# A two-layer decoder on one core: the first layer's two halves, one after the other, against both halves in one instruction stream with the next block's first half laid between the experts' products of the block before

**Profiler page.** The page is one execution under the profiler, slowest core; times in us unless marked ns, Lnnn a source line. Parts: engine busy times, 40 slices in busy tenths (PEclk is TensorE's granted clock), DMA queues, the critical chain, the costliest instruction groups (busy, mean ns, idle before and its releaser), DMA issues. The chain is left out here.

```text
span 3226.7 us, 32677 instructions
## 1 busy us (share of the span) xinstructions
PE 2833.9 (88%) x10001; PEld 1271.9 (39%) x10002; DVE 1366.5 (42%) x2154; ACT 738.0 (23%) x1526; POOL 737.7 (23%) x789
## 2 busy tenths in 40 slices
PE   3979898797989779798978979897799989999987
PEld 1144334314443431344343234434344445555543
DVE  1931366394136529413563841455331022222227
ACT  1120235212022531202253120235310011111122
POOL 1710211071021108102110801211006012222236
PEclk9879997887999788799988879998899999999998
DMA  9000000400000040000003000000234046656536
GB/s 322 1 26 0 0 1 1 125 1 26 0 1 1 1 125 0 27 0 0 1 1 110 15 27 0 1 1 1 97 133 190 0 129 200 190 185 192 163 113 196
DMA packets 150780, 209.92 MB, mean 65 GB/s; under 512 B 11328, under 2 KB 97344, under 8 KB 150656
## 3 DMA queue, kind: packets, MB, share of 16 engines
q1 hardware_dynamic: 125056, 124.40, 12.1%
q0 software_dynamic: 25600, 83.91, 7.7%
HBM read 202.90 MB, written 79.69 MB: 88 GB/s over the span
## 5 line engine op out<-in xcount | busy, mean ns | idle before, releaser
L267 POOL TENSOR_TENSOR u<-xpT,dbc 128x512 f32<-128x512 f32 x224 | 276.4, 1264 | 529.3 <-ACT dbc L252 514.6
L298 DVE TENSOR_TENSOR_SCAN h<-ps,u 128x512 f32<-128x512 f32 x256 | 291.7, 1201 | 29.8 <-POOL u L267 18.3
L1640 PE MATMUL ps_expert<-w_gu,rowsT 128*128 x768 | 272.5, 499 | 16.5 <-DMA w_dn<-in_w_down 16.4
L210 PE MATMUL ps<-h,ones_at 128*32 128x512 f32 x512 | 225.3, 733 | 9.4 <-DVE h L298 3.4
L568 PE MATMUL ps<-w_qkv,x_rowsT 128*128 128x512 f32 x384 | 180.6, 628 | 5.8 <-PEq L1184 5.8
L1660 PE MATMUL ps_expert<-w_dn,hT_exp 96*128 x384 | 181.2, 593 | 0.6 <-DVE hT_exp L1699 0.6
L1640 PEld LDWEIGHTS ps_expert<-w_gu,rowsT 128*128 128x128 f32 x768 | 141.1, 194 | 99.7 <-issue 24.8
L754 DVE TENSOR_TENSOR sq<-sq 128x1024 f32<-128x1024 f32 (+3 forms) x128 | 105.6, 835 | 135.9 <-POOL sq L701 135.9
L1004 DVE TENSOR_REDUCE nmx<-ps 128x2 f32<-128x256 f32 (+3 forms) x128 | 105.5, 824 | 102.7 <-PE ps L839 101.5
L934 ACT ACTIVATE pr<-ps,nmx 128x128 f32<-128x128 f32 (+3 forms) x256 | 120.7, 522 | 119.3 <-DVE nmx L1004 119.3
L692 POOL TENSOR_TENSOR sq<-sq,r_rows 128x1024 f32<-128x1024 f32 x16 | 37.5, 2346 | 478.7 <-DVE r_rows L719 478.7
(11 more groups left out here) (256 smaller groups left out, 4537.7 us busy)
## 6 DMA issues: line engine op xcount, KB each, us to landing
w_gu<-in_w_gate SPq DMA_DIRECT2D x96, 384.0 KB
w_gu<-in_w_up SPq DMA_DIRECT2D x96, 384.0 KB
w_dn<-in_w_down SPq DMA_DIRECT2D x96, 384.0 KB
expert_rows<-zeros SPq DMA_DIRECT2D x4, 6144.0 KB, 25.7
rows<-expert_rows POOLq DMA_DIRECT2D x96, 256.0 KB, 3.1
expert_out<-y_exp POOLq DMA_DIRECT2D x96, 256.0 KB, 2.4
x_inT<-in_xT SPq DMA_DIRECT2D x5, 1024.0 KB, 6.5
x_rows<-in_x SPq DMA_DIRECT2D x4, 1024.0 KB, 6.5
```

Source lines behind the costliest of these rows:

```text
L210: nc.tensor.matmul(st.ps[c * 32:(c + 1) * 32, 4, :], st.ones_at[:, 32 - s:64 - s], h[:, i % RING, :], start=(s == 0), stop=(s == STATE - 1 ...
L267: nc.gpsimd.tensor_tensor(u[:, i % RING, :], xpT[:, c, :], dbc[:, s % 2, :], ALU.mult).then_inc(sem["product"], 1)
L298: nc.vector.tensor_tensor_scan(h[:, i % RING, :], decay_ps[:, c, s:s + 1].to_broadcast([P, S]), u[:, i % RING, :], 0.0, ALU.mult, ALU.add) ...
L1640: last = nc.tensor.matmul(ps[:, 2 + p, 0:2 * INNER], rowsT[:, p, k, :], w_gu[:, bass.ds(at, 1), k, :].rearrange("p a n -> p (a n)"), start ...
```

**Old kernel.**

| what | us |
|---|---|
| time, median of 3 (3225.05 to 3227.95) | 3225.49 |
| the profiled execution, its time / its span | 3228.23 / 3226.7 |
| first input projection of block 0 (L183) starts | 46.8 |
| last input projection product (block 3) starts | 1770.4 |
| first score product of block 0 (L469) starts, last of block 3 | 214.7, 1931.5 |
| window 47 to 176, first recurrence: PE / DVE / ACT / POOL busy | 121.92 / 90.27 / 18.25 / 69.13 |
| window 214 to 338, first experts' pass: PE / DVE / ACT / POOL busy | 121.79 / 20.25 / 11.22 / 13.21 |
| PE of the 96 expert tiles waited for DMA of w_down | 16.4 |

**Task.**

```python
# layer 0, recurrence
x_proj = x @ proj_in_w.T + proj_in_b
delta = jax.nn.softplus(x_proj @ B_w.T)
h = h * sigA + x_t[:, :, None] * d_t[:, None, :]          # for each t
y_t = h.sum(axis=1) @ C_w.T + D_param * x_t
y = y @ proj_out_w.T + proj_out_b                          # then y + x, residual, norm
...
# layer 0, similarity
kv = k_v @ W_k.T + b_k
out = jnp.einsum('bij,bjd->bid', p, kv)
sim = jnp.einsum('bid,bjd->bij', out, kv) * scale          # norm of rows, softmax
...
# layer 0, two experts
h0 = gelu(x @ W0a.T + b0a);  out0 = h0 @ W0b.T + b0b
h1 = relu(x @ W1a.T + b1a);  out1 = h1 @ W1b.T + b1b
out0 * mask0 + out1 * (1.0 - mask0)
```

**Modification.** The loop's first three passes are taken out of it. A new function runs them for the four blocks in one block of instructions without barriers. Each engine's instructions come from two generators, one for recurrence and similarity (the mix), one for the two experts; each yields a planned time ahead of a piece, and `weave` puts the pieces into the engine's queue in the order of these times. The mix of block b is planned at 200 b, its experts at 200 (b + 1). The experts' products are planned evenly over the 200. The four strips of one state are now summed in four products back to back, with eight scanned tiles in place of four. The experts run one after the other (relu, now on ScalarE, then gelu), and use banks 4 to 7, the mix banks 0 to 3. The layer's output goes to memory (x3, x3T) and is loaded again in the loop over the two attention passes, whose weights are loaded between the two layers behind a barrier. The first layer's weights are loaded in groups, each waited for where it is first used. Apart from this, the 32 experts' weights lie in memory in the order of the tiles and come in two transfers for each expert in place of three.

```diff
+def weave(*streams):
+
+
+    waiting = [[next(s), n, s] for n, s in enumerate(streams)]
+    while waiting:
+        first = min(waiting, key=lambda w: w[:2])
+        following = next(first[2], None)
+        if following is None:
+            waiting.remove(first)
+        else:
+            first[0] = following
+
+def joined(parts):
+    for part in parts:
+        for time in part:
+            yield time
...
+PERIOD = 200.0
+
+
+class MixPlan:
+
+    xp = staticmethod(lambda c: 4.7 * c)
+    z = 18.8
+    kv = 22.3
+    soft = 22.2
+    delta = 26.0
+    scan = staticmethod(lambda i: 30.5 + 1.53 * i)
+    spread = staticmethod(lambda s: 27.0 + s if s < 2 else MixPlan.scan(KC * (s - 1)) + 0.4)
+    total = staticmethod(lambda s: MixPlan.scan(KC * s + KC - 1) + 1.5)
+    sums = 129.0
+    y = staticmethod(lambda c: 129.5 + 1.2 * c)
+    out = staticmethod(lambda k, j: 134.0 + 4.0 * k + j)
+    row = staticmethod(lambda j: 150.0 + 1.5 * j)
+    mix = 159.0
+    similar = staticmethod(lambda j: 164.0 + j)
+    affine = staticmethod(lambda j: 172.0 + 2 * j)
+    final = staticmethod(lambda j: 184.0 + 2 * j)
...
+HRING = 8
+def mix_tensor(nc, st, sem, pe, b):
+
+    X, XT, base, nth = st.x[b % 2], st.xT[b % 2], PERIOD * b, mix_nth
+    A, M = st.mixing, MixPlan
+    for c in range(KC):
+        for k in range(KC):
+            yield base + M.xp(c) + 0.9 * k
+            if c == 0 and k == 0:
+                pe.wait_ge(sem["xT_loaded"], nth("xT_loaded", b, 16))
+                if b == 0:
+                    pe.wait_ge(st.loaded["first"], 16 * st.loads["first"])
+            if k == 0 and b:
+                pe.wait_ge(sem["xt_ready"], nth("xt_ready", b - 1, NT + c + 1))
+            last = nc.tensor.matmul(st.ps[:, c, :], st.w_in[:, k, c * P:(c + 1) * P], st.xT_in[:, k, :],
+                                    start=(k == 0), stop=(k == KC - 1))
+        last.then_inc(sem["xp_psum"], 1)
...
+    yield base + M.spread(0)
+    spread(0)
+    yield base + M.spread(1)
+    spread(1)
+    for s in range(STATE):
+        if s + 2 < STATE and s:
+            yield base + M.spread(s + 1)
+            spread(s + 1)
+        if s == STATE - 2:
+            yield base + M.spread(s + 1)
+            spread(s + 1)
+        yield base + M.total(s)
+        if s == 0:
+            pe.wait_ge(sem["kv_ready"], nth("kv_ready", b, 1))
+        pe.wait_ge(sem["scanned"], nth("scanned", b, KC * (s + 1)))
+        for c in range(KC):
+            last = nc.tensor.matmul(st.ps[c * 32:(c + 1) * 32, 3, :], st.ones_at[:, 32 - s:64 - s],
+                                    A.h[:, (s * KC + c) % HRING, :], start=(s == 0), stop=(s == STATE - 1),
+                                    tile_position=(0, c * 32))
+        last.then_inc(sem["summed"], 1)
...
+def mix_vector(nc, st, sem, dve, b):
+
+    X, base, nth = st.x[b % 2], PERIOD * b, mix_nth
+    A, M = st.mixing, MixPlan
...
+    for i in range(STATE * KC):
+        s, c = i // KC, i % KC
+        yield base + M.scan(i)
+        if i + 1 < STATE * KC and by_vector(i + 1):
+            own_product(i + 1)
+        if by_vector(i):
+            dve.wait_ge(sem["own_product"], nth("own_product", b, i + 1 - shared_out(i + 1)))
+        else:
+            dve.wait_ge(sem["product"], nth("product", b, shared_out(i + 1)))
+        if s >= 2:
+            dve.wait_ge(sem["summed"], nth("summed", b, s - 1))
+        nc.vector.tensor_tensor_scan(
+            A.h[:, i % HRING, :], decay_ps[:, c, s:s + 1].to_broadcast([P, S]),
+            A.u[:, i % RING, :], 0.0, ALU.mult, ALU.add).then_inc(sem["scanned"], 1)
...
+FFN_WORK = ((0.0, 0.0), (195.0, 112.0), (201.0, 118.0))
+def ffn_time(work):
+
+    for (t0, w0), (t1, w1) in zip(FFN_WORK, FFN_WORK[1:]):
+        if work <= w1:
+            return t0 + (work - w0) * (t1 - t0) / (w1 - w0)
+    return t1 + work - w1
+
+
+MM = 0.858
+FFN_ONE = (KC * NF + NF * NT) * MM
+ffn_up_at = lambda e, f, k: ffn_time(1.0 + FFN_ONE * e + MM * (KC * f + k))
+ffn_down_at = lambda e, j, f: ffn_time(1.0 + FFN_ONE * e + MM * (KC * NF + NF * j + f))
...
+def ffn_tensor(nc, st, sem, mixed, pe, b):
+
+    X, XT, base, nth = st.x[b % 2], st.xT[b % 2], PERIOD * (b + 1), ffn_nth
+    F = st.ffn
...
+    for e, (up, down) in enumerate(((st.w_1a, st.w_1b), (st.w_0a, st.w_0b))):
+        for f in range(NF):
+            m = NF * e + f
+            for k in range(KC):
+                yield base + ffn_up_at(e, f, k)
+                if m >= 2 and k == 0:
+                    pe.wait_ge(sem["h_ready"], nth("h_ready", b, m - 1))
+                last = nc.tensor.matmul(st.ps[:, 4 + f % 2, :], up[:, k, f * P:(f + 1) * P], XT[:, k, :],
+                                        start=(k == 0), stop=(k == KC - 1))
+            last.then_inc(sem["up_psum"], 1)
+        for j in range(NT):
+            m = NT * e + j
+            for f in range(NF):
+                yield base + ffn_down_at(e, j, f)
+                if m == 0 and f == 0:
+                    pe.wait_ge(sem["score_ready"], nth("score_ready", b, 1))
+                if m >= 2 and f == 0:
+                    used, nth_row = (sem["part_row"], m - 1) if m - 2 < NT else (sem["row_ready"], m - 1 - NT)
+                    per = "part_row" if m - 2 < NT else "row_ready"
+                    pe.wait_ge(used, nth(per, b, nth_row))
+                if j == 0:
+                    pe.wait_ge(sem["h_ready"], nth("h_ready", b, NF * e + f + 1))
+                last = nc.tensor.matmul(st.ps[:, 6 + j % 2, :], F.hT[:, f, j * P:(j + 1) * P], down[:, f, :],
+                                        start=(f == 0), stop=(f == NF - 1))
+            last.then_inc(sem["out_psum"], 1)
...
+            @block.sync
+            def _(sp):
+                load_transposed(nc, st, T, 0, sp, mixed["xT_loaded"])
+                for group in ("first", "small"):
+                    for t, src, of in loads:
+                        if of == group:
+                            sp.dma_start(t, src).then_inc(st.loaded[group], 16)
+                    if group == "first":
+                        sp.dma_start(st.ctxT[:, :], T["ctxT"][0]).then_inc(mixed["ctx_loaded"], 16)
+                sp.dma_start(st.x[0][:, :, :], T["x"][0].rearrange("(j p) d -> p j d", p=P)).then_inc(mixed["x_loaded"], 16)
+                for group in ("out", "sim", "ffn"):
+                    for t, src, of in loads:
+                        if of == group:
+                            sp.dma_start(t, src).then_inc(st.loaded[group], 16)
+                weave(joined(mix_sync(nc, st, mixed, sp, T, b) for b in range(NB)),
+                      joined(ffn_sync(nc, st, experts, sp, T, b) for b in range(NB)))
+                sp.wait_ge(st.loaded["rows_stored"], 32 * NB)
+                sp.wait_ge(st.loaded["zeroed"], 16 * NB)
+
+            @block.tensor
+            def _(pe):
+                weave(joined(mix_tensor(nc, st, mixed, pe, b) for b in range(NB)),
+                      joined(ffn_tensor(nc, st, experts, mixed, pe, b) for b in range(NB)))
+
...
+def polynomial_pass(nc, st, sem, T, b):
...
+            @block.sync
+            def _(sp):
+                sp.wait_ge(sem["rows_stored"], b * 32 + 32)
+                sp.dma_start(st.x[:, :, :], T["x3"][bass.ds(b, 1), :, :].rearrange("a (j p) d -> p (a j) d", p=P)
+                             ).then_inc(sem["x_loaded"], 16)
+                sp.dma_start(st.ctx[:, :, :], T["ctx"][bass.ds(b, 1), :, :].rearrange("a (j p) c -> p (a j) c", p=P)
+                             ).then_inc(sem["ctx_loaded"], 16)
+                sp.wait_ge(sem["ctx_loaded"], 16)
...
+                sp.dma_start(st.xT_in[:, :, :], T["x3T"][bass.ds((b + 1) % NB, 1), :, :].rearrange(
+                    "a (k p) t -> p (a k) t", p=P)).then_inc(sem["xT_loaded"], 16)
+                sp.wait_ge(sem["xT_loaded"], 16)
...
+                sp.dma_start(st.xT_in[:, :, :], T["x3T"][0].rearrange("(k p) t -> p k t", p=P)
+                             ).then_inc(sem["weights_loaded"], 16)
+                for t, src in loads:
                     sp.dma_start(t, src).then_inc(sem["weights_loaded"], 16)
+                sp.wait_ge(sem["weights_loaded"], 16 * (1 + len(loads)))
...
         with nc.Fori(0, NB) as b:
             def again():
                 with nc.Block() as block:
                     clear(nc, sem, block)
-            recurrence_pass(nc, st, sem, T, b)
-            again()
-            similarity_pass(nc, st, sem, T)
-            again()
-            two_expert_pass(nc, st, sem, T, b)
-            again()
-            polynomial_pass(nc, st, sem)
+            polynomial_pass(nc, st, sem, T, b)
             again()
             softmax_pass(nc, st, sem, T, b)
...
+        first_layer(nc, st, T)
+        second_layer(nc, st, T)
...
-                    for src, lo in ((w_gate, 0), (w_up, INNER)):
-                        sp.dma_start(w_gu[:, bass.ds(at, 1), :, lo:lo + INNER].rearrange("p a k n -> p (a k) n"),
```

(201 more changed lines are left out.)

797 lines of the change are left out of this document (366 added, 431 removed).

**Outcome.** Faster: a run takes 7.1% less time than it did.

The kernel takes 2998.2 us (median of 4, 2993.9 to 3003.4) against 3225.7 before; the ratio is 0.929, 95% interval 0.928 to 0.931, 227 us less. The profiled execution's span is 2992.4 us. This is 33 us above the forecast of 2965.

A forecast was written before the change was run, and what follows sets the result against it. It took TensorE's own work to bound each shared period of the first layer, 210 us with waits. The sum 3226 - 253 (layer) - 8 (transposes) - 10 (weight waits) = 2955 became 2965 us for stalls, range 2915 to 3040.

The forecast's parts named there:

- a shared period is bound by TensorE's own work: First layer, experts under the next block's mix: TensorE's work estimated at 204 us a period, 210 with queue waits.
- The terms named for it: TensorE's work per period: experts 110, strips 18, projections 27, spreads 15, transposes 13, small products 18; put at 204 us.
- Strips overlap, four back to back: Strip sums in the mix: four together cost about 1.1 us, 18 us a block, against 56 one after another.
- The case of no overlap: Milder, likelier failure: strip sums that don't overlap add 38 us to each of three periods, giving 3070 us.
- The first mix, without barriers: Block 0's mix in the first layer, with no experts beside it: forecast to take 158 us.
- The start at 10 us: Kernel start, no longer waiting for all weights: 10 us, where block 0 began at 46.8 before.
- The last experts: Experts of the last block at the end of the first layer, after the shared periods: forecast at 125 us.
- The load barrier: After the first layer: second layer's weights and transposed rows, 6.6 MB at 360 GB/s, add 22 us.
- the layer before: First layer before the change: 46.8 + 293 + 3 x 286 = 1198 us, with later mixes read as 161.
- The expert tiles: Behind the first layer: they lose most of their 16.4 us of waiting for weights, 10 us.
- the 8 us from the transposes: Polynomial pass: it loses its final transposes, about 2 us in each block, 8 in all.
- The 10 us that the forecast added to its sum for stalls: Whole kernel: the sum gave 2955 us, and 2965 was predicted, a little above it for stalls.

**Why the prediction was right in its direction and 33 us low.**

- The main cause. The kernel is 227 us faster because the experts' products of one block now run under the mix (recurrence and similarity) of the next, with the strip sums of a state side by side: three shared periods of 219.4 us in place of 295.5 each for the two halves apart, 228 us. With the two halves queued one after the other and all else of the change kept, the kernel took 3228.9 us beside 3229.2 for the one before, and both halves together 296.7 us: without the overlap there is no gain. The overlap alone is not enough either. With the overlap kept and each strip sum queued by itself the kernel took 3144.7 us, a period 273.0: that is 22 us less a period than before, against 76 with both. The grouped sums free time of TensorE that only the other stream's products can fill.
- The prediction said that a shared period is bound by TensorE's own work and put it at 210 us, 204 of work and 6 of waits. TensorE was busy 211.9 of 219.9 us. For added work the mechanism held: with the strip sums apart TensorE was busy 53 us longer in a period and the period was 53 us longer. The step that was mis-sized is the work. The terms named for it (experts 110, strip sums 18, projections 27, spreads 15, transposes 13, small products 18) add up to 201, not 204. Measured in the second shared period, each record counted up to the start of the next, they are 121, 16, 28, 17, 6.5 and 23. So the experts' products were 11 too low and the small ones 5, with the transposes 6.5 too high.
- What the work missed most is the clock: the terms took full clock throughout, and the granted clock over the period was 0.95. The four stretches of the period at the lower of the two levels:

```profile
410.30:417.10 6.80, 6.80 (x21) 4.79 (x21) 0.50 (x3) 0.72 (x1) 2.06 (x2) 0.50 0.69 206
447.80:451.20 3.40, 3.40 (x6) 1.18 (x4) 0.00 (x0) 1.28 (x2) 0.00 (x0) 0.50 0.28 77
454.60:458.10 3.50, 3.50 (x5) 1.47 (x5) 3.47 (x3) 0.60 (x1) 3.50 (x3) 0.51 0.00 0
611.70:618.50 6.80, 5.21 (x12) 2.83 (x13) 6.36 (x15) 1.59 (x7) 1.26 (x1) 0.50 0.00 0
```

- In them TensorE is busy for 18.9 us, which is 9.4 us more than the same work at the full level (an estimate: half of 18.9); 12 of the 18.9 us are products of the experts. The first stretch begins among the products of two columns that score the experts, the second right behind small products of 128 columns, the last within a wait of 5.1 us. The other part of the experts' 11 us is their length: where a product stands next to one of another shape it takes up to 0.2 us more. A state took 5.68 us, where the forecast's 1.1 for its strips, 0.94 for its spread and 3.43 for four products give 5.47, 3 us over 16 states. With 2 us more of waits than forecast a period is 9.4 us longer, 28 over three.
- The statement that TensorE's own work is what bounds a period went too far. With 32 of the experts' products left out, 27.5 us of work, the periods became only 6 us shorter, and the last experts, which run alone, the full 27.
- "Strips overlap, four back to back cost about 1.1 us, 18 us a block" held: 17.05 us of busy time in a period (16 up to the start of what follows), 1.00 us a state. It was read from pairs in the attention pass. The case of no overlap was priced at 38 us a period; with the strip sums queued apart it was 53, since a strip sum that stands between other products takes about 1 us and its neighbours become longer too.
- "The first mix, without barriers, takes 158" missed by 18 us, the second largest term: it took 176, more than the 168 before. With a state's four sums behind its four scans TensorE stands idle for 1 to 2 us in nearly every state, the next spread (the product that copies one state's delta to all rows) comes later, and the granted clock over the first mix is 0.66. With the strip sums apart the first mix took 162.9 us at a clock of 0.90. That is 13 of the 18; how they divide between the later sums and the clock, and what the other 5 are, was not tracked down.
- The start at 10 us (10.0) held. The last experts took 130 in place of 125. The load barrier took 21 us where 22 were forecast, by luck in part: the 6.6 MB at 360 GB/s that the forecast names are 18 us, and the barrier ran at 320 GB/s.
- Luck brought the sum near. The layer after the change was forecast to end at 945 us and ended at 995, 50 later (28 from the periods, 18 from the first mix, 5 from the last experts). But the layer before was taken as 1198 us and is 1226, since the mix of a later block was read as 161 us and takes 170.7. So the saving in the layer was forecast as 253 and came out as 231, a miss of 22 made of 50 and 28 of opposite sign.
- Behind the first layer 18 us were forecast and 3 came. The expert tiles gained what was forecast and a little more: TensorE waits 11.5 us less for weights (16.4 to 4.9). Of the 8 us from the transposes that the polynomial pass loses little came: from the first product of an attention block to its first causal product it is 162 to 164 us after and 164 before. And the stretch between first and last causal product of the softmax pass, with the same number of instructions, became 5 us longer in each block, at a granted clock of 0.82 in place of 0.88; why the clock is lower there stays open. The 10 us that the forecast added to its sum for stalls took up part of both misses.
- The even spread matters as such: with the same overlap planned but the experts' products put densely at the head of each period the kernel took 3093.9 us, 96 more, a period 251 us.

**What to carry to other kernels.**

Two passes are worth weaving when one leaves TensorE with gaps and the other is nothing but TensorE, and taking work off TensorE in the first pays only once the second fills the gaps: here either step alone gave 22 us a period or nothing, both 76. The shared period is then at least TensorE's sum of both, at the clock that the shared stretch will have. The length of a stage is taken from first product to first product; the difference of two last products was 10 us off in a stage of 171. In a queue of fixed order the filling work must be spread over the whole length of the other chain: dense, it starves the chain and then leaves the engine idle. When a period stands near a second bound, taking work out of it gives back little; and a grouping that saves the engine's time can cost time where the engine is not the bound: four sums at once made the mix that ran alone 13 us longer.

**What the runs showed of the hardware that was not expected.**

- Four products of 128 rows by 32 columns, 512 columns long, into four strips took 1.00 us together; one such product between full ones took 0.98, and the full ones beside it 1.05 where 0.86 is their time among their like. A change of shape costs on both sides.
- The same stretch of the recurrence had a granted clock of 0.61 (10 to 125.5 us, gaps of 1 to 2 us in nearly every state, PE busy 84.7 of 115.5 us) with the sums grouped and 0.97 with them one by one (10 to 115.1 us, PE busy 99.2 of 105.1 us). In both it fell to the lower level at 35 us; grouped it stayed there for 95.6 us in one piece, one by one for 7 us.
- The softmax pass, with the same 527 matmul instructions, had a granted clock of 0.82 after the change and 0.88 before, and took 80.2 us in place of 75.3 between its first and last causal product.
- Leaving out 27.5 us of products lowered the granted clock of the period from 0.95 to 0.90; TensorE's busy time fell by 19.9 us only, 7.6 less than was left out.
